# Head output normalised one step earlier, its row sums spread two steps earlier, in a two-layer transformer kernel

## The chip, the cores and the metric

The kernel runs on one core of a Trainium2 chip. The time is device time in microseconds (us) of one execution. The engines are named as the profile names them: PE (matrix multiply, with its weight loads as PEld), DVE (vector), ACT (scalar), POOL (GpSimd) and SP (which here only issues DMAs). The engines run side by side and order themselves by semaphores.

## The reference

Two layers work on 1024 tokens of 256 features. Layer 0 is attention with 16 query heads that share 4 key and value heads, then a mixture of 64 small experts. Layer 1 is a state-space mixer and a mixture of 8 experts. The change touches only the attention of layer 0:

```python
q = (x @ Wq.T).reshape(b, t, N_HEADS, HEAD_DIM).transpose(0, 2, 1, 3)
...
q = _qknorm(q, q_scale)
k = _qknorm(k, k_scale)
...
scores = jnp.einsum('bhtd,bhsd->bhts', q, k) * scale
causal = jnp.tril(jnp.ones((t, t), dtype=bool))
scores = jnp.where(causal, scores, jnp.finfo(scores.dtype).min)
attn = jax.nn.softmax(scores, axis=-1)
out = jnp.einsum('bhts,bhsd->bhtd', attn, v)
out = out.transpose(0, 2, 1, 3).reshape(b, t, N_HEADS * HEAD_DIM)
return out @ Wo.T
```

## The kernel before

**Heads, groups, steps.** The queries are halved: tokens 0 to 511 and 512 to 1023. A "head" m of the kernel is one query head on one half, so there are 32 of them. Four heads of one half make a phase, and two phases (the first half of the tokens, then the second) make a group g with one key and value head; there are four groups. Head m has four steps n = 4m to 4m+3, each of which scores 128 query rows against the keys that the causal mask leaves (1 to 4 blocks of 128 keys in a first-half phase, 5 to 8 in a second-half phase). So there are 128 steps with scores (n = 0 to 127) and some before and after. Group g has steps 32g to 32g+31, and what is said here of steps 32 to 63 repeats in the other groups, up to the ends.

**A software pipeline with fixed lags.** Each engine runs its own loop over n, and the order in it is that of the code. In step n:

- PE does scores(n) (two or one 512-wide pieces, each as three matmuls of high and low parts, lines 1203 to 1205, then the mask, line 1293), transposes of the probabilities of step n-2 (line 1301; a single fifth block goes a step later), one third of a value product (below), and then the projections and other "rotating" work of that step.
- The value product of head m, PV, is made in three parts in steps 4m+6, 4m+7 and 4m+8 (PVLAG = 6), all into one PSUM bank. Its first part in a second-half phase is the longest (four key blocks, 12 matmuls of 512 columns). Before the first part of head m+1, PE waits until head m's result has been read out.
- DVE does the row maximum (mx, line 855) and the bias (negb, line 860) of step n, the low parts of the probabilities (pT_lo, line 869), and low parts of queries, keys and values (qT_lo, kT_lo, v_lo) and sums.
- ACT does the high parts of the probabilities (pT_hi, line 574), the exponential of step n (prob, line 585), and copies of the rest.

**The head's output.** The reciprocals of the 4 row sums of head m (rinv, line 922) are made on DVE in step 4m+6. PE spreads them over a bank by four transposes (ps<-ident,rinv, line 1367) at the end of step 4m+8 (RLAG = 8), ACT copies them into r_sb (line 622), and DVE multiplies the PV bank by r_sb into o_f (line 913) in step 4m+9 (OLAG = 9), between negb and pT_lo of that step. ACT then makes oT_hi (line 647) at the end of its step 4m+9, and POOL subtracts for oT_lo (line 444).

**The three rotating banks.** Everything on PE but scores and PV is written to one of three PSUM banks in turn, in an order that `bank_plan` writes out from the lags: p (transposed probabilities of a step), kv, q and qt (projection of keys and values, projection of queries, their transposes, one of each for every 128 tokens), kt (transposed keys), r (the spread row sums) and y (output projection of two tiles, 24 matmuls, lines 1203 to 1205 with wo). Before it writes a bank PE waits, in `bank_free`, until the work placed three places earlier has been read: for p that is pT_lo, for qt it is qT_lo, both on DVE, for r it is ACT's r_sb. So the place of r in the order settles what the work after it waits for.

```python
kind, index = BANK_ORDER[place - 3]
if kind == "p":
    pe.wait_ge(pT_lo_done, index + 1)
elif kind == "r":
    pe.wait_ge(r_copied, index + 1)
```

**Normalisation of queries and keys.** Once in a phase DVE runs a chain of small instructions on [128, 20] tiles (`norm_part`, lines 837 to 846) spread over five steps, at the end of its step.

Of the kernel before, what the change touches and what calls it, by code (L numbers as in the profile page):

```python
# [9 lines left out]
ALU = mybir.AluOpType  # L10
# [30 lines left out]
STEPS = HEADS * 4  # L41
PHASE = 4 * HPG
PVLAG = 6
RLAG = 8
OLAG = 9
YLAG = 23
FIRST = -12
LAST = STEPS - PHASE + YLAG + 2
# [1 line left out]
NP = 3  # L50
# [3 lines left out]
PV_BANK = 6  # L54
# [12 lines left out]
def head_at(n, lag):  # L67

    m, r = divmod(n - lag, 4)
    return m if r == 0 and 0 <= m < HEADS else None  # L70
# [34 lines left out]
def norm_part_at(n):  # L105

    for half in range(PHASES):
        s = n - (FIRST if half == 0 else PHASE * (half - 1))
        part = s - (5 if half % 2 or half == 0 else 8)
        if 0 <= part < 5:  # L110
            return half, part
    return None


def bank_plan():

    order, at, groups, needed, first_unit, whole_head = [], {}, 0, {}, {}, {}
    for n in range(FIRST, LAST):
        row = at.setdefault(n, [])

        def take(kind, index, detail=None):
            row.append((kind, index, detail, len(order)))
            order.append((kind, index))
# [9 lines left out]
        for kind, index in projection_at(n):  # L133
            take(kind, index)
        m = head_at(n, RLAG)
        if m is not None:
# [26 lines left out]
def program(nc, x_d, w_attn_d, w_out_d, qk_scale_d, gate0_d, ffn0_d, c_d, wmod_d, const_d,  # L163
# [9 lines left out]
    with ctx:  # L173
# [113 lines left out]
        ps = ctx.enter_context(nc.psum_tensor("ps", [P, 8, 512], F32))  # L287
# [242 lines left out]
        def _(act):  # L530
# [36 lines left out]
            def probs_high(index, detail, place):  # L567
                k, u, j0, nb = detail
                m, g, c, h, qi = step_of(k)
                unit = UNIT_BASE[m] + u  # L570
                act.wait_ge(p_transposed, index + 1)
                if unit >= NUNITS:
                    act.wait_ge(pv_done, UNIT_FREE[unit - NUNITS])
                nc.scalar.activation(pT_hi[:, unit % NUNITS, 0:nb, qi * P:(qi + 1) * P],  # L574
                                     ps[:, ROTATING[place % 3], 0:nb * P].rearrange("p (j t) -> p j t", j=nb),
                                     ACT.Copy).then_inc(pT_hi_done, 1)

            def softmax_step(n):
                m, g, c, h, qi = step_of(n)
                w = blocks(n) * P  # L580
                pair = 2 * (n % 2)
                act.wait_ge(bias_ready, n + 1)
                if n >= 3:
                    act.wait_ge(p_transposed, STEP_TRANSPOSED[n - 3])
                nc.scalar.activation(prob[:, n % 3, 0:w],  # L585
                                     ps[:, pair:pair + 2, :].rearrange("p b k -> p (b k)")[:, 0:w], ACT.Exp,
                                     bias=negb[:, n % 2:n % 2 + 1], scale=rqs[:, 4 * c + qi, h:h + 1],
                                     accum_out=rsum[:, m % 2, qi:qi + 1]).then_inc(exp_done, 1)

            def keys_values(j, bank):  # L590
                act.wait_ge(kv_projected, j + 1)
                nc.scalar.activation(sqk[:], ps[:, bank, 0:HD], ACT.Square,
                                     accum_out=rs_in[:, 16 + j % 4:17 + j % 4]).then_inc(key_sums, 1)
                nc.scalar.activation(v_hi[:, j % 16, :], ps[:, bank, HD:2 * HD], ACT.Copy).then_inc(v_split, 1)
                act.wait_ge(key_sums, j + 1)

            def queries(j, bank):
                act.wait_ge(projected, j + 1)
                if j >= 1:
                    act.wait_ge(square_sums, j)  # L600
                nc.scalar.activation(sq[:], ps[:, bank, :], ACT.Square).then_inc(squares, 1)
                if j >= 2:
                    act.wait_ge(q_transposed, j - 1)
                nc.scalar.activation(q_f[:, j % 2, :], ps[:, bank, :], ACT.Copy).then_inc(q_copied, 1)

            def queries_high(j, bank):
                act.wait_ge(q_transposed, j + 1)
                t = j % NT
                nc.scalar.activation(qT_hi[:, :, t * P:(t + 1) * P],
                                     ps[:, bank, :].rearrange("p (h t) -> p h t", h=HPG),  # L610
                                     ACT.Copy, scale=qks[:, 0:1]).then_inc(qT_hi_done, 1)

            def keys_high(half, bank):
                act.wait_ge(k_transposed, half + 1)
                nc.scalar.activation(kT_hi[:, half % 3, :], ps[:, bank, :], ACT.Copy,
                                     scale=qks[:, 1:2]).then_inc(kT_hi_done, 1)

            def spread_sums(m, bank):
                act.wait_ge(r_spread, m + 1)
                if m >= 2:  # L620
                    act.wait_ge(o_normed, m - 1)
                nc.scalar.activation(r_sb[:, m % 2, :], ps[:, bank, :], ACT.Copy).then_inc(r_copied, 1)

            for n in range(FIRST, LAST):
                for kind, index, detail, place in BANK_AT[n]:
                    if kind == "p":
                        probs_high(index, detail, place)
                if 0 <= n < STEPS:
                    softmax_step(n)
                for kind, index, detail, place in BANK_AT[n]:  # L630
                    bank = ROTATING[place % 3]
                    if kind == "kv":
                        keys_values(index, bank)
                    elif kind == "q":
                        queries(index, bank)
                    elif kind == "qt":
                        queries_high(index, bank)
                    elif kind == "kt":
                        keys_high(index, bank)
                    elif kind == "r":  # L640
                        spread_sums(index, bank)
                m = head_at(n, OLAG)
                if m is not None:
                    act.wait_ge(o_normed, m + 1)
                    if m >= HPG and m % HPG == 0:
                        act.wait_ge(wo_done, 2 * (m // HPG))
                    nc.scalar.activation(oT_hi[:, m % HPG, :], o_f[:], ACT.Copy).then_inc(oT_hi_done, 1)  # L647
# [95 lines left out]
        def _(dve):  # L743
# [154 lines left out]
            def add_output(y, bank):  # L898
                dve.wait_ge(wo_done, y + 1)
                t0 = 2 * (y % 4)  # L900
                nc.vector.tensor_tensor(x[:, t0:t0 + 2, :], x[:, t0:t0 + 2, :],
                                        ps[:, bank, :].rearrange("p (r d) -> p r d", r=2), ALU.add).then_inc(y_added, 1)

            for n in range(FIRST, LAST):
                if 0 <= n < STEPS:
                    row_bias(n)
                m = head_at(n, OLAG)
                if m is not None:
                    dve.wait_ge(pv_done, NP * (m + 1))
                    dve.wait_ge(r_copied, m + 1)  # L910
                    if m >= 1:
                        dve.wait_ge(oT_lo_done, m)
                    nc.vector.tensor_tensor(o_f[:], ps[:, PV_BANK, :], r_sb[:, m % 2, :], ALU.mult).then_inc(o_normed, 1)
                for kind, index, detail, place in BANK_AT[n]:
                    if kind == "p":
                        probs_low(index, detail, place)
                m = head_at(n, RLAG - 2)
                if m is not None:
                    dve.wait_ge(exp_done, 4 * m + 4)
                    if m >= 2:  # L920
                        dve.wait_ge(r_spread, m - 1)
                    nc.vector.reciprocal(rinv[:, m % 2, :], rsum[:, m % 2, :]).then_inc(row_inv, 1)
                for kind, index, detail, place in BANK_AT[n]:
                    bank = ROTATING[place % 3]
                    if kind == "kv":
                        keys_values(index, bank)
                    elif kind == "q":
                        query_sums(index)
                    elif kind == "qt":
                        queries_low(index, bank)  # L930
                    elif kind == "kt":
                        keys_low(index, bank)
                    elif kind == "y":
                        add_output(index, bank)
                chain = norm_part_at(n)
                if chain is not None:
                    norm_part(*chain)
                if n == STEPS + 1:
                    dve.wait_ge(y_added, 4 * NG - 2)
                    row_stats(lambda t: x[:, t, :], range(4), link)  # L940
# [699 lines left out]
```

## Time and profile before

| what | value |
|---|---|
| median of 3 runs | 924.02 us (919.67 to 925.37) |
| the profiled execution | 921.18 us |
| its span, first to last instruction | 919.4 us |
| mean granted PE clock | 0.941 |
| attention, scores of step 0 to scores of step 127 | 49.96 to 488.65 us |

The profiled execution is the one that all rows come from; 1.8 us of its time lie outside the span. It was shorter than the median by 0.3%. The page gives sums over the whole span; the timeline gives each instruction's start and length, and in brackets how long the engine had been idle before it and what ended that.

### The profile page before, as it was taken

How to read it: one execution, taken by the hardware profiler on the slowest of the kernel's cores; microseconds unless marked ns; L12 is line 12 of the kernel's file. 1: busy time of each engine (PE TensorE's matmuls, PEld its weight loads, DVE VectorE, ACT ScalarE, POOL GpSimd, SP SyncE). 2: the span in 40 equal slices, each digit the busy share in tenths (PEclk: the TensorE clock that was granted, in tenths of full speed). 3: DMA queues.
4: the chain of work that ended last, by engine and by line, in shares of the span. 5: the costliest groups of instructions: out<-in, count | busy, mean ns of one | idle time of the engine just before them, and what ended most of it. 6: DMA issues, size and time to landing. Idle time of an engine off the chain costs nothing.

```text
span 919.4 us, 13272 instructions
## 1 busy us (share of the span) xinstructions
PE 790.6 (86%) x4582; PEld 646.2 (70%) x4582; DVE 565.3 (61%) x1317; ACT 418.9 (46%) x929; POOL 192.8 (21%) x145
## 2 busy tenths in 40 slices
PE   3787999989999899998998687999995347999992
PEld 3666788877888778887897566888884144666661
DVE  5647758677586775867766584656668962333333
ACT  3456757657577574775754312333332012333320
POOL 1005201142010430102301111332320103333310
PEclk9979999999999999999999688999997657999997
DMA  5000000100001000000000713333305311111104
GB/s 183 1 6 30 2 1 1 35 24 1 1 1 35 24 2 1 1 1 24 2 1 1 289 52 125 122 101 113 113 35 228 137 47 46 38 43 43 46 11 137
DMA packets 16752, 48.37 MB, mean 53 GB/s; under 512 B 2445, under 2 KB 7950, under 8 KB 15536
## 3 DMA queue, kind: packets, MB, share of 16 engines
q1 hardware_dynamic: 13440, 41.37, 12.9%
q0 software_dynamic: 2208, 5.12, 1.9%
q10 hardware_dynamic: 1040, 1.05, 0.4%
q8 instruction: 38, 0.62, 0.3%
q14 instruction: 26, 0.21, 0.1%
HBM read 43.07 MB, written 5.37 MB: 53 GB/s over the span
## 4 chain that ended last, share of the span: by engine, by line
PE 76%; DVE 14%; DMA 3%; ACT 3%; issue 2%; POOL 0%; SPq 0%; DVEq 0%; POOLq 0%; ACTq 0%
PE ps L1203 16%; PE ps L1204 16%; PE ps L1205 15%; PE ps L1527 9%; PE ps L1301 5%; PE ps L1545 4%; DVE mx L855 2%; DVE pT_lo L869 1%; PE ps L1367 1%; DVE stat L770 1%; PE ps L1213 1%; PE ps L1379 1%; PE ps L1537 1%; PE ps L1354 1%; DMA wbc<-combine 1%
## 5 line engine op out<-in xcount | busy, mean ns | idle before, releaser
L585 ACT ACTIVATE prob<-ps,negb,rqs 128x128 f32<-128x128 f32 (+7 forms) x128 | 106.7, 833 | 67.5 <-DVE negb L860 66.6
L574 ACT ACTIVATE pT_hi<-ps 128x512 fp32r<-128x512 f32 (+1 forms) x192 | 88.8, 491 | 64.5 <-PE ps L1301 58.2
L855 DVE TENSOR_REDUCE mx<-ps 128x1 f32<-128x128 f32 (+7 forms) x128 | 96.4, 753 | 26.1 <-PE ps L1293 24.6
L869 DVE TENSOR_TENSOR pT_lo<-ps,pT_hi 128x512 fp32r<-128x512 f32 (+1 forms) x192 | 99.8, 547 | 1.9 <-ACT pT_hi L574 1.8
L444 POOL TENSOR_TENSOR oT_lo<-o_f,oT_hi 128x512 fp32r<-128x512 f32 x32 | 41.3, 1290 | 281.8 <-ACT oT_hi L647 281.8
L1527 PE MATMUL ps<-wgu,xgT 128*128 x184 | 88.6, 605 | 1.0 <-ACT xgT L717 1.0
L1301 PE MATMUL ps<-ident,prob 128*128 128x128 f32 x576 | 86.1, 276 | 0.7 <-DVE qT_lo L889 0.4
L1203 PE MATMUL ps<-pT_hi,v_hi 128*128 128x512 f32 x192 | 72.9, 380 | 13.4 <-DVE pT_lo L869 13.4
L1203 PE MATMUL ps<-kT_hi,qT_hi 128*128 128x512 f32 (+1 forms) x192 | 70.0, 364 | 5.4 <-ACT prob L585 3.6
L1204 PE MATMUL ps<-kT_lo,qT_hi 128*128 128x512 f32 (+1 forms) x192 | 66.7, 347 | 0.0
L1205 PE MATMUL ps<-kT_hi,qT_lo 128*128 128x512 f32 (+1 forms) x192 | 66.5, 346 | 0.0
L1205 PE MATMUL ps<-pT_hi,v_lo 128*128 128x512 f32 x192 | 66.3, 345 | 0.0
L1204 PE MATMUL ps<-pT_lo,v_hi 128*128 128x512 f32 x192 | 66.2, 345 | 0.0
L1301 PEld LDWEIGHTS ps<-ident,prob 128*128 128x128 f32 x576 | 61.7, 141 | 2.6 <-DVE v_lo L878 0.9
L1203 PE MATMUL ps<-hT_hi,w_hi 128*128 128x512 f32 x136 | 55.6, 409 | 0.0
L734 ACT ACTIVATE th<-ps 128x512 f32<-128x512 f32 x23 | 13.7, 597 | 91.6 <-PE ps L1527 91.6
L1204 PE MATMUL ps<-hT_lo,w_hi 128*128 128x512 f32 x136 | 54.8, 403 | 0.0
L1205 PE MATMUL ps<-hT_hi,w_lo 128*128 128x512 f32 x136 | 54.5, 401 | 0.0
L960 DVE SCALAR_TENSOR_TENSOR fa<-th,ps 128x512 f32<-128x512 f32 x34 | 23.3, 685 | 49.2 <-ACT th L667 49.2
L667 ACT ACTIVATE th<-ps 128x512 f32<-128x512 f32 x34 | 20.3, 597 | 71.5 <-PE ps L1205 71.5
L1203 PE MATMUL ps<-wqkv_hi,hT_hi 128*128 128x512 f32 (+1 forms) x128 | 48.1, 376 | 5.0 <-DVE pT_lo L869 3.5
L1527 PEld LDWEIGHTS ps<-wgu,xgT 128*128 128x128 f32 x184 | 33.8, 195 | 25.7 <-issue 24.6
(255 smaller groups left out, 1971.0 us busy)
## 6 DMA issues: line engine op xcount, KB each, us to landing
wbc<-combine SPq DMA_DIRECT2D x16, 512.0 KB
wgu<-in_gate_up SPq DMA_DIRECT2D x8, 1024.0 KB, 12.3
w_raw<-in_ffn SPq DMA_DIRECT2D x17, 384.0 KB, 8.9
wdn<-in_down SPq DMA_DIRECT2D x1, 4096.0 KB, 17.4
wqkv_raw<-in_w_attn SPq DMA_DIRECT2D x4, 768.0 KB, 4.2
wo_raw<-in_w_out SPq DMA_DIRECT2D x4, 512.0 KB, 3.3
x<-in_x ACTq DMA_DIRECT2D x1, 1024.0 KB, 7.0
wmod<-in_wmod SPq DMA_DIRECT2D x1, 1024.0 KB, 9.8
```

The source lines that it names most:

```text
L444: nc.gpsimd.tensor_tensor(oT_lo[:, m % HPG, :], o_f[:], oT_hi[:, m % HPG, :], ALU.subtract).then_inc(oT_lo_done, 1)
L574: nc.scalar.activation(pT_hi[:, unit % NUNITS, 0:nb, qi * P:(qi + 1) * P], ps[:, ROTATING[place % 3], 0:nb * P].rearrange("p (j t) -> p j ...
L585: nc.scalar.activation(prob[:, n % 3, 0:w], ps[:, pair:pair + 2, :].rearrange("p b k -> p (b k)")[:, 0:w], ACT.Exp, bias=negb[:, n % 2:n % ...
L855: nc.vector.reduce_max(mx[:, i:i + 1], ps[:, pair:pair + 2, :].rearrange("p b k -> p (b k)")[:, 0:w], AX.X).then_inc(row_max, 1)
L869: nc.vector.tensor_tensor(pT_lo[dst], ps[:, ROTATING[place % 3], 0:nb * P].rearrange("p (j t) -> p j t", j=nb), pT_hi[dst], ALU.subtract). ...
L960: nc.vector.scalar_tensor_tensor(fa[:, hf, :], th[:, hf, :], 1.0, ps[:, 4 + 2 * hf, :], ALU.add, ALU.mult).then_inc(silu_done, 1)
L1203: nc.tensor.matmul(out, w_hi_, m_hi, start=start, stop=False, skip_group_check=True)
L1204: nc.tensor.matmul(out, w_hi_, m_lo, start=False, stop=False, skip_group_check=True)
L1205: return nc.tensor.matmul(out, w_lo_, m_hi, start=False, stop=stop, skip_group_check=True)
L1301: ins = nc.tensor.transpose(ps[:, ROTATING[place % 3], j * P:(j + 1) * P], prob[:, k % 3, (j0 + j) * P:(j0 + j + 1) * P], ident[:])
L1527: ins = nc.tensor.matmul(ps[:, bank, :], xgT[:, b % 2, kc, :], wgu[:, bass.ds(e, 1), c:c + H1].rearrange("p a c -> p (a c)"), start=(kc == ...
L1545: ins = nc.tensor.matmul(ps[:, 2 + b % 2, 0:D], hidT[:, b % 2, c, :], wdn[:, bass.ds(e, 1), c, :].rearrange("p a d -> p (a d)"), start=(c ...
```

## The change

RLAG goes from 8 to 6 and OLAG from 9 to 8. The four transposes of rinv, and r_sb, move from step 4m+8 to step 4m+6, and with them their place in the rotation of the three banks. rinv itself is made in step 4m+5 (RLAG - 1), before it was 4m+6 (RLAG - 2). The multiplication into o_f moves from the middle of DVE's step 4m+9 to the end of its step 4m+8, behind the rotating work of that step and ahead of `norm_part`. ACT's oT_hi stays where it was (OLAG + 1 = 9). No instruction is added or taken away.

```diff
-RLAG = 8
-OLAG = 9
+RLAG = 6
+OLAG = 8
...
-                m = head_at(n, OLAG)
+                m = head_at(n, OLAG + 1)
                 if m is not None:
                     act.wait_ge(o_normed, m + 1)
...
             for n in range(FIRST, LAST):
                 if 0 <= n < STEPS:
                     row_bias(n)
-                m = head_at(n, OLAG)
-                if m is not None:
-                    dve.wait_ge(pv_done, NP * (m + 1))
-                    dve.wait_ge(r_copied, m + 1)
-                    if m >= 1:
-                        dve.wait_ge(oT_lo_done, m)
-                    nc.vector.tensor_tensor(o_f[:], ps[:, PV_BANK, :], r_sb[:, m % 2, :], ALU.mult).then_inc(o_normed, 1)
...
-                m = head_at(n, RLAG - 2)
+                m = head_at(n, RLAG - 1)
...
                     elif kind == "y":
                         add_output(index, bank)
+                m = head_at(n, OLAG)
+                if m is not None:
+                    dve.wait_ge(pv_done, NP * (m + 1))
+                    dve.wait_ge(r_copied, m + 1)
+                    if m >= 1:
+                        dve.wait_ge(oT_lo_done, m)
+                    nc.vector.tensor_tensor(o_f[:], ps[:, PV_BANK, :], r_sb[:, m % 2, :], ALU.mult).then_inc(o_normed, 1)
                 chain = norm_part_at(n)
```

PE, from the last transposes of step 38 (qt of the eighth query tile) to the start of y in step 39, before; in brackets the semaphores waited for:

```order
L1354 MATMUL ps<-ident,q_f 128x128 x3
L1203 MATMUL ps<-kT_hi,qT_hi 128x512 [waits exp_done]
L1204 MATMUL ps<-kT_lo,qT_hi 128x512
L1205 MATMUL ps<-kT_hi,qT_lo 128x512
L1293 MATMUL ps<-mask_b,ident_b 128x128
L1301 MATMUL ps<-ident,prob 128x128 [waits exp_done,qT_lo_done]
L1301 MATMUL ps<-ident,prob 128x128
L1203 MATMUL ps<-pT_hi,v_hi 128x384 [waits pT_lo_done]
L1204 MATMUL ps<-pT_lo,v_hi 128x384
L1205 MATMUL ps<-pT_hi,v_lo 128x384
L1203 MATMUL ps<-wo_hi,oT_hi 128x256 [waits oT_lo_done,wo_ready,pT_lo_done]
```

The same place on PE after the change, which now begins behind qt with r:

```order
L1367 MATMUL ps<-ident,rinv 128x128 [waits row_inv,qT_lo_done]
L1367 MATMUL ps<-ident,rinv 128x128 x3
L1203 MATMUL ps<-kT_hi,qT_hi 128x512 [waits exp_done]
L1204 MATMUL ps<-kT_lo,qT_hi 128x512
L1205 MATMUL ps<-kT_hi,qT_lo 128x512
L1293 MATMUL ps<-mask_b,ident_b 128x128
L1301 MATMUL ps<-ident,prob 128x128 [waits exp_done,pT_lo_done]
L1301 MATMUL ps<-ident,prob 128x128
L1203 MATMUL ps<-pT_hi,v_hi 128x384 [waits pT_lo_done]
L1204 MATMUL ps<-pT_lo,v_hi 128x384
L1205 MATMUL ps<-pT_hi,v_lo 128x384
L1203 MATMUL ps<-wo_hi,oT_hi 128x256 [waits oT_lo_done,wo_ready,qT_lo_done]
```

With r between qt and p of step 39, each bank's turn moves on by one: r waits for qT_lo of the seventh tile, the transposes of step 39 wait for pT_lo of step 38 in place of a qT_lo, and y waits for qT_lo of the eighth tile, placed in step 38, in place of a pT_lo.

DVE, end of step 36 and step 37, before (rs_in<-sq is the last rotating work of step 36):

```order
L883 TENSOR_REDUCE rs_in<-sq 128x4 [waits squares]
L855 TENSOR_REDUCE mx<-ps 128x1 [waits scored]
L860 TENSOR_SCALAR negb<-mx,rqs 128x1 [waits exp_done,row_max]
L913 TENSOR_TENSOR o_f<-ps,r_sb 128x512 [waits oT_lo_done,r_copied,pv_done]
L869 TENSOR_TENSOR pT_lo<-ps,pT_hi 128x4x128 [waits pT_hi_done]
L889 SCALAR_TENSOR_TENSOR qT_lo<-ps,qks,qT_hi 128x4x128 [waits qT_hi_done]
L837 TENSOR_SCALAR rs_in<-rs_in 128x20 [waits square_sums,key_sums]
```

The same place on DVE after the change:

```order
L883 TENSOR_REDUCE rs_in<-sq 128x4 [waits squares]
L934 TENSOR_TENSOR o_f<-ps,r_sb 128x512 [waits oT_lo_done,r_copied,pv_done]
L855 TENSOR_REDUCE mx<-ps 128x1 [waits scored]
L860 TENSOR_SCALAR negb<-mx,rqs 128x1 [waits exp_done,row_max]
L869 TENSOR_TENSOR pT_lo<-ps,pT_hi 128x4x128 [waits pT_hi_done]
L915 RECIPROCAL rinv<-rsum 128x4 [waits r_spread,exp_done]
L889 SCALAR_TENSOR_TENSOR qT_lo<-ps,qks,qT_hi 128x4x128 [waits qT_hi_done]
L837 TENSOR_SCALAR rs_in<-rs_in 128x20 [waits square_sums,key_sums]
```

o_f moved ahead of mx and negb of step 37, and rinv of the next head moved in ahead of qT_lo.

## Rows read from the trace of the kernel before

**Rows 1.** Page, parts 1 and 2: busy time of engines, granted clock by slice.

```profile
PE 790.6 (86%) x4582; PEld 646.2 (70%) x4582; DVE 565.3 (61%) x1317; ACT 418.9 (46%) x929; POOL 192.8 (21%) x145
...
PEclk9979999999999999999999688999997657999997
```

**Rows 2.** Windows: the attention stretch; columns us, busy (x) by engine, clock, DMA.

```profile
50.00:490.00 440.00, 416.60 (x2729) 359.08 (x2729) 311.73 (x717) 286.17 (x674) 91.04 (x55) 0.99 0.03 10
```

**Rows 3.** Groups by line from 50 to 490 us: busy, mean ns, idle before.

```profile
L1203 PE MATMUL ps<-pT_hi,v_hi 128*128 128x512 f32 (+3 forms) x180 | 68.6, 381 | 12.4 <-DVE pT_lo L869 12.4
L1203 PE MATMUL ps<-wqkv_hi,hT_hi 128*128 128x256 f32 (+1 forms) x112 | 41.7, 372 | 4.0 <-DVE pT_lo L869 3.5 <-DVE v_lo L878 0.4
L1367 PE MATMUL ps<-ident,rinv 128*128 128x128 f32 x120 | 18.3, 275 | 0.0
L913 DVE TENSOR_TENSOR o_f<-ps,r_sb 128x512 f32<-128x512 f32 x30 | 20.4, 682 | 0.5
```

**Rows 4.** Timeline near 181 to 187 us: steps 37 to 39, four engines.

```profile
179.82 0.41 DVE L855 TENSOR_REDUCE mx<-ps 128x1 f32<-128x256 f32 x1
180.40 0.68 DVE L913 TENSOR_TENSOR o_f<-ps,r_sb 128x512 f32<-128x512 f32 x1
...
182.37 1.29 POOL L444 TENSOR_TENSOR oT_lo<-o_f,oT_hi 128x512 fp32r<-128x512 f32 x1 [14.61 <-ACT oT_hi L647]
182.47 1.21 DVE L837 TENSOR_SCALAR rs_in<-rs_in 128x20 f32<-128x20 f32 x1
...
184.65 0.28 DVE L869 TENSOR_TENSOR pT_lo<-ps,pT_hi 128x128 fp32r<-128x128 f32 x1
184.99 0.39 PE L1203 MATMUL ps<-wo_hi,oT_hi 128*128 128x256 f32 x1 [0.33 <-DVE pT_lo L869]
...
185.43 0.68 ACT L609 ACTIVATE qT_hi<-ps,qks 128x512 fp32r<-128x512 f32 x1
...
186.14 0.75 DVE L889 SCALAR_TENSOR_TENSOR qT_lo<-ps,qks,qT_hi 128x512 fp32r<-128x512 f32 x1 [1.13 <-ACT qT_hi L609]
```

**Rows 5.** Timeline near 162 to 164 us: step 33, DVE, then PE.

```profile
161.95 0.28 DVE L878 TENSOR_TENSOR v_lo<-ps,v_hi 128x128 fp32r<-128x128 f32 x1
...
163.32 1.28 DVE L869 TENSOR_TENSOR pT_lo<-ps,pT_hi 128x512 fp32r<-128x512 f32 x2
...
164.16 0.29 PE L1203 MATMUL ps<-wqkv_hi,hT_hi 128*128 128x256 f32 x1
```

**Rows 6.** Timeline of PE near 178 us: step 36 ends, step 37 begins.

```profile
178.39 0.60 PE L1367 MATMUL ps<-ident,rinv 128*128 128x128 f32 x4
178.75 0.36 PE L1203 MATMUL ps<-kT_hi,qT_hi 128*128 128x256 f32 x1
```

**Rows 7.** Timeline near 198 to 204 us: steps 43 to 46, DVE, then PE.

```profile
197.75 0.69 DVE L855 TENSOR_REDUCE mx<-ps 128x1 f32<-128x512 f32 x1 [0.61 <-PE ps L1293]
...
200.21 0.75 DVE L895 SCALAR_TENSOR_TENSOR kT_lo<-ps,qks,kT_hi 128x512 fp32r<-128x512 f32 x1 [1.19 <-ACT kT_hi L615]
...
203.90 0.50 PE L1203 MATMUL ps<-pT_hi,v_hi 128*128 128x512 f32 x1 [0.88 <-DVE pT_lo L869]
```

**Rows 8.** Timeline near 255 to 259 us: steps 57 to 59.

```profile
255.02 1.23 DVE L841 TENSOR_TENSOR rs_t<-rs_y 128x20 f32<-128x20 f32 x1
...
258.45 0.93 PE L1301 MATMUL ps<-ident,prob 128*128 128x128 f32 x7
...
259.08 0.19 ACT L585 ACTIVATION_READ_ACCUMULATOR prob<-ps,negb,rqs 128x1 f32 x1
```

**Rows 9.** Timeline near 501 to 505 us: the last head.

```profile
500.90 0.18 DVE L922 RECIPROCAL rinv<-rsum 128x4 f32<-128x4 f32 x1
...
501.22 0.62 PE L1367 MATMUL ps<-ident,rinv 128*128 128x128 f32 x4
...
502.57 0.69 DVE L913 TENSOR_TENSOR o_f<-ps,r_sb 128x512 f32<-128x512 f32 x1 [1.49 <-ACT r_sb L622]
...
505.32 0.39 PE L1203 MATMUL ps<-wo_hi,oT_hi 128*128 128x256 f32 x1 [1.32 <-POOL oT_lo L444]
```

## The prediction

> **What bounds the kernel now.** I read the page first. PE is busy for 790.6 of 919.4 us, more than any other engine, and where the change works, from 50 to 490 us, it is busy for 416.6 of 440 us at a granted clock of 0.99 [rows 1, 2]. So this stretch is PE's: a gain can come only out of PE's 23.4 us of idle time, and a loss comes from anything that makes PE wait more. The groups by line say what PE waits for. 12.4 us lie before the first matmul of a head's value product (PV) and 3.5 us before projections, and both are ended by DVE's pT_lo [rows 3]. Neither the four transposes of the row sums (idle before them 0.0) nor o_f (0.5) is waited for to speak of [rows 3]. So o_f is never late by itself. What counts is the 0.6 us that it takes in DVE's queue, what stands behind it there, and which bank wait PE meets once r stands elsewhere in the rotation.
>
> I then walked the timeline of one group of heads (steps 32 to 63), since PE's waits repeat in all groups, and asked at each: does the chain that ends it grow or shrink?
>
> **The three edits, priced.** No instruction is added, so the price is order alone.
>
> 1. *The transposes and their place on PE.* They take 0.36 to 0.38 us from start to next start (178.39 to 178.75, and 501.22 to 501.60 in the tail) [rows 6, 9]; I take 0.38. Moving them from the end of step 4m+8 to that of step 4m+6 makes all that PE does between these places 0.38 us later and nothing after it. While PE is the bound that is worth nothing. It costs 0.38 wherever PE's next wait is ended by a chain on DVE and ACT that starts between the two places, for the 0.38 saved later only becomes idle time.
> 2. *The banks.* r now takes its turn behind the work of step 4m+6. After it, PE waits for work placed one turn earlier or later than before, as the order shows for y.
> 3. *o_f and rinv on DVE.* o_f costs 0.60 from its start to the next (180.40 to 181.00). It leaves the place between negb and pT_lo and stands before mx and negb. For pT_lo, DVE's sum is the same. mx and negb, and behind them the exponential and ACT's queue, come 0.60 later, unless DVE idles before mx: then o_f is free, and pT_lo comes up to 0.60 earlier. rinv (0.17) only swaps places beside a wait for ACT; I take nothing for it.
>
> **The walk through steps 32 to 63.**
> - Step 33: PE's second kv projection starts at once on the first pT_lo (0.16 idle before its weight load), and DVE ran from v_lo (161.95) to there without a gap [rows 5]. The chain starts at the kv projection of step 32, now 0.38 later: +0.38.
> - Step 38, PV of head 8: the chain starts at the last query projection of step 36, which now has both that 0.38 and the r of head 7 ahead of it: 0.76 in all, +0.38 more. mx of step 37 (179.82) follows it and now also o_f: 0.76 + 0.60 = 1.36 later [rows 4].
> - Step 39, y: the largest term. y started at 184.99, ended by pT_lo of 184.65 [rows 4]. It will wait for qT_lo of the last query tile, which ended at 186.14 + 0.75 = 186.89. That qT_lo hangs on qT_hi (185.43), and this on the chain of negb and exponentials behind mx of step 37, with no slack in it: so 1.36 later, 188.25. PE's own time for y would be 184.99 + 0.76 + 0.38 = 186.13. So PE stands 2.1 us in steps 38 to 39, most of it first at the transposes of step 39, which wait for pT_lo of step 38 (184.65 + 0.28 + 1.36 = 186.29). +2.1.
> - Step 42, PV of head 9, the largest wait of before (1.6 us): DVE idled until y's last matmul, and everything from there to pT_lo, o_f included, is the same set in another order. 0.
> - Step 46, PV of head 10 (203.90): the chain starts at the scores of step 43 (mx at 197.75, ended by PE), runs over kT_lo (200.21, ended by ACT) and has 0.11 us of slack, at o_f [rows 7]. r now stands before step 43: 0.38 - 0.11 = +0.27.
> - Steps 49 to 51: o_f stands behind v_lo of step 48, delays mx of step 49 by some 0.3, and this runs on to the query transposes of step 51: +0.3. Step 53 is the one place where o_f falls into an idle gap of DVE and takes 0.6 from a wait, of which the shift of v_lo gives back 0.5: -0.1. Together +0.2.
> - Step 59: the second half of the transposes will wait for r_sb of head 13, which ACT can start only after the exponential of step 58 (259.08 + 0.19) and which takes 0.60: 259.87. PE is there at about 258.9 + 0.38 = 259.3 [rows 8]. At least +0.55, with the later mx of before +0.65.
>
> Sum of a full group: 0.38 + 0.38 + 2.1 + 0.27 + 0.2 + 0.65 = 4.0 us. The first group has no y in its first steps and waits there for DVE anyway; it pays only the last three terms, 1.1. The last has no projections in its second half: 3.1. In all 1.1 + 2 x 4.0 + 3.1 = 12.2.
>
> **The tail gives something back.** The last head's rinv was made only at 500.90, its transposes at 501.22, and o_f waited for r_sb until 502.57; PE then idled 1.32 for oT_lo until 505.32 [rows 9]. Now r_sb is ready early and o_f starts as PV ends, about 501.22 + 0.38 + 0.1 = 501.7. PE has that much less to idle: -0.8.
>
> Net +11.4: 921.18 + 11.4 = 932.6 us for an execution like the profiled one. The median is 0.3% above it, so I forecast 935 us; with half or one and a half of the walk's sum 929 to 941.
>
> **Where a rule of the skill meets a row.** rs_in of [128, 20] began at 182.47, 0.10 after POOL's oT_lo (182.37, 1.29), took 1.21 us and ended with it [rows 4]. It is on the chain to y, and rs_t at 255.02 does the same with 1.23 [rows 8]. The Trainium skill ("SBUF — State Buffer", section "SBUF: two separate sides") has it that VectorE and GpSimd share a port pair as an exclusive lock, which whoever starts first keeps for the whole instruction; the trace agrees. That makes the order of the two starts a rival.
>
> **Rivals.**
> - *DVE starts before POOL.* Both hang on the same qT_hi of step 37, rs_in over qT_lo and oT_lo over oT_hi, and were 0.10 apart. If rs_in starts first, as an early oT_hi or a late POOL would make it, the chain to y is 1.21 - 0.17 = 1.04 us shorter in three groups: -3.1, 929.5 for the profile, 932 as median. Against it: nothing in the edits changes the two distances from qT_hi. 12%.
> - *Only y's new bank counts.* The 0.38 and 0.60 shifts are absorbed by slack I overlooked. Then y alone pays 186.89 - 184.99 - 0.38 = 1.5 us in three groups, less the tail: +3.7, 928 as median. For it: the shifts are sums over long chains, this one is a single wait. 20%.
> - *The change pays (the other side).* The mechanism is the third edit: o_f leaves the place before pT_lo, on which PE waits for each PV, and falls into DVE's idle time before mx. Then each wait of PV shrinks by up to 0.60: 12 of the 16 first-half places have such a wait of 0.5 or more, and 3 in the projections, 15 x 0.6 = 9 us, with the tail -9.8, 914 as median. It decides from where DVE is idle for 0.6 us between its last rotating work of step 4m+8 and mx of 4m+9, and r's new bank is never late. Against it: DVE is idle so at step 53, and not at steps 33, 37 and 45. That y's wait is reached before qT_lo would have to be wrong too. 13%.
>
> **Chances and range.** The forecast has 55%. Its own range 929 to 941 and the two milder rivals, with 2 or 3 us for the spread of medians (919.67 to 925.37 in three runs), give 924 to 943; what is left out is the paying rival and some of the tails. A change of 1%, 9 us, is about what a measurement of this kernel tells from none: from 933.3 on it counts as slower. That is some three quarters of the forecast and a third of the first rival, and almost nothing of the second: 0.48. Faster by over 1% is most of the last: 0.11. Within 1%: 0.41.
>
> **What the new profile would show.** y in steps 39, 71 and 103 released by qT_lo, and the transposes before it by pT_lo, with some 2 us of PE idle; PV of head 8 waiting about 1.0 where it was 0.6; idle before the transposes of step 59 ended by r_sb; PE's idle time from 50 to about 500 us near 36 us; the idle before oT_lo's reader in the tail about 0.5. PE idle near 23 us would make the sum wrong, and PV waits of 0 to 0.3 in first-half phases would make the last rival right.

## The result, and the profile after the change

| | median | range, runs |
|---|---|---|
| before | 921.85 us | 919.55 to 925.37, 4 |
| after | 930.61 us | 927.72 to 936.24, 4 |

The ratio is 1.0125 with a 95% interval of 1.0072 to 1.0178: slower by 8.8 us, against 935 us forecast (range 924 to 943). The same two kernels in a later set of runs gave 933.24 against 918.97 us, ratio 1.0159 (1.0092 to 1.0226). The profiled execution of the changed kernel took 927.72 us, with a span of 925.9 us.

The page after, parts 1 and 2 (beside [rows 1]):

```profile
PE 787.7 (85%) x4581; PEld 643.8 (70%) x4582; DVE 564.5 (61%) x1317; ACT 420.7 (45%) x929; POOL 192.7 (21%) x145
...
PEclk9999999999999999999999788999997757999997
```

The engines do the same work. Span 6.5 us longer with PE 2.9 us less busy: the time is in PE's idle time. The windows say where; the first row is the stretch that is used below as a measure, from the start of the scores of step 6 to the start of the last addition of an output tile, the second the one of [rows 2] (columns as there):

```profile
62.73:516.11 453.38, 419.62 (x2753) 361.56 (x2751) 311.61 (x723) 283.33 (x652) 93.47 (x57) 0.99 0.03 10
50.00:490.00 440.00, 407.12 (x2668) 350.22 (x2667) 304.03 (x701) 281.45 (x660) 89.60 (x54) 0.99 0.03 10
```

From 50 to 490 us PE now idles 440.00 - 407.12 = 32.9 us (the same up to 500 us), where it was 23.4. The stretch itself took 440.81 us before (68.39 to 509.20) and takes 453.38 now: +12.6. The span grew by only 6.5, above all because this execution reached step 6 5.7 us earlier (62.73 against 68.39), as a second execution of the kernel before did too (last section).

Groups by line, 50 to 490 us, after (beside [rows 3]):

```profile
L1301 PE MATMUL ps<-ident,prob 128*128 128x128 f32 x542 | 82.5, 276 | 7.6 <-DVE pT_lo L869 2.8 <-DVE v_lo L878 2.3 <-ACT r_sb L622 1.4
L1203 PE MATMUL ps<-pT_hi,v_hi 128*128 128x512 f32 (+3 forms) x176 | 66.8, 379 | 12.8 <-DVE pT_lo L869 12.8
L1203 PE MATMUL ps<-wqkv_hi,hT_hi 128*128 128x256 f32 (+1 forms) x108 | 39.5, 366 | 3.9 <-DVE pT_lo L869 3.1 <-DVE v_lo L878 0.3
L1203 PE MATMUL ps<-wo_hi,oT_hi 128*128 128x256 f32 x112 | 33.0, 295 | 3.0 <-DVE qT_lo L889 3.0
L934 DVE TENSOR_TENSOR o_f<-ps,r_sb 128x512 f32<-128x512 f32 x29 | 19.8, 682 | 0.0
```

The reader sees a new wait: the output projection (wo_hi,oT_hi) waits 3.0 us in all for qT_lo, and the transposes of probabilities wait for pT_lo (2.8), for v_lo (2.3, in steps 19, 51 and 83) and for r_sb (1.4). PV's total (12.8) has hardly moved. The timeline of steps 37 to 39 shows the new waits one by one (beside [rows 4]):

```profile
175.59 0.68 DVE L934 TENSOR_TENSOR o_f<-ps,r_sb 128x512 f32<-128x512 f32 x1
...
176.19 0.41 DVE L855 TENSOR_REDUCE mx<-ps 128x1 f32<-128x256 f32 x1
...
177.50 0.50 PE L1203 MATMUL ps<-pT_hi,v_hi 128*128 128x512 f32 x1 [1.15 <-DVE pT_lo L869]
...
178.71 1.27 POOL L444 TENSOR_TENSOR oT_lo<-o_f,oT_hi 128x512 fp32r<-128x512 f32 x1 [15.88 <-ACT oT_hi L647]
178.82 1.19 DVE L837 TENSOR_SCALAR rs_in<-rs_in 128x20 f32<-128x20 f32 x1
...
180.99 0.28 DVE L869 TENSOR_TENSOR pT_lo<-ps,pT_hi 128x128 fp32r<-128x128 f32 x1
...
181.32 0.44 PE L1301 MATMUL ps<-ident,prob 128*128 128x128 f32 x2 [0.94 <-DVE pT_lo L869]
...
182.47 0.75 DVE L889 SCALAR_TENSOR_TENSOR qT_lo<-ps,qks,qT_hi 128x512 fp32r<-128x512 f32 x1 [1.21 <-ACT qT_hi L609]
...
183.28 0.39 PE L1203 MATMUL ps<-wo_hi,oT_hi 128*128 128x256 f32 x1 [0.99 <-DVE qT_lo L889]
```

o_f stands ahead of mx; PV of head 8 waits 1.15 us; in step 39 PE waits 0.94 for pT_lo and 0.99 for qT_lo, where it had 0.33 in all. Four more places, each of which a term of the sum named: scores of step 46 and PV of step 46, then the transposes of step 59 with the r_sb that ends their wait, then the tail (beside [rows 7 to 9]):

```profile
200.37 0.44 PE L1203 MATMUL ps<-kT_hi,qT_hi 128*128 128x384 f32 x1 [0.89 <-ACT prob L585]
...
202.03 0.55 PE L1203 MATMUL ps<-pT_hi,v_hi 128*128 128x512 f32 x1 [0.68 <-DVE pT_lo L869]
...
259.10 0.59 ACT L622 ACTIVATE r_sb<-ps 128x512 f32<-128x512 f32 x1
...
259.74 0.44 PE L1301 MATMUL ps<-ident,prob 128*128 128x128 f32 x2 [0.46 <-ACT r_sb L622]
...
509.46 0.69 DVE L934 TENSOR_TENSOR o_f<-ps,r_sb 128x512 f32<-128x512 f32 x1 [0.91 <-PE ps L1205]
...
512.23 0.39 PE L1203 MATMUL ps<-wo_hi,oT_hi 128*128 128x256 f32 x1 [0.67 <-POOL oT_lo L444]
```

**A part of the loss is PE's clock.** Windows after, then the windows of the kernel before that hold the same steps:

```profile
202.00:206.00 4.00, 3.97 (x14) 2.99 (x15) 1.27 (x5) 2.11 (x6) 3.38 (x3) 0.57 0.02 4
303.00:308.00 5.00, 4.00 (x22) 3.94 (x22) 2.43 (x7) 1.85 (x5) 0.00 (x0) 0.67 0.01 3
```

```profile
200.00:210.00 10.00, 8.75 (x61) 7.41 (x60) 7.16 (x18) 7.23 (x22) 9.28 (x6) 1.00 0.01 2
300.00:310.00 10.00, 9.56 (x80) 8.98 (x78) 6.50 (x23) 4.50 (x11) 0.32 (x1) 1.00 0.08 14
```

The seventh number is the clock. In this execution of the kernel before it was full all through the stretch. After, PE ran twice at its lower level (1.2 GHz of 2.4) for 3.4 us, once in step 46 behind the waits shown above, once in step 71 behind the two waits before y. What that costs is read from the repeats of the same steps at full clock: steps 68 to 72 took 16.79 us in this execution, steps 36 to 40 and 100 to 104 took 15.30 and 15.29, so 1.5 us; steps 44 to 48 took 9.39, 76 to 80 and 108 to 112 took 7.81, so 1.6 us. Without the two the stretch is 450.3 us, +9.5.

### The profile page after: what moved, and what is told of

The parts are those of the page before. It is cut to its first block, busy times and chain, and to the rows that moved or that the text cites. A ratio compares the mean times of both kernels' runs of the same rounds, so it can differ in the third digit from the quotient of the medians.

```text
span 925.9 us, 13272 instructions
## 1 busy us (share of the span) xinstructions
PE 787.7 (85%) x4581; PEld 643.8 (70%) x4582; DVE 564.5 (61%) x1317; ACT 420.7 (45%) x929; POOL 192.7 (21%) x145
## 4 chain that ended last, share of the span: by engine, by line
PE 67%; DVE 19%; issue 6%; ACT 5%; DMA 3%; POOL 0%; SPq 0%; DVEq 0%; ACTq 0%; POOLq 0%
PE ps L1203 14%; PE ps L1204 13%; PE ps L1205 13%; PE ps L1527 9%; PE ps L1545 4%; PE ps L1301 4%; DVE mx L855 4%; DVE o_f L934 2%; DVE pT_lo L869 1%; DVE stat L770 1%; PE ps L1213 1%; PE ps L1379 1%; PE ps L1537 1%; PE ps L1367 1%; DMA wbc<-combine 1%
## 5 line engine op out<-in xcount | busy, mean ns | idle before, releaser
L585 ACT ACTIVATE prob<-ps,negb,rqs 128x128 f32<-128x128 f32 (+7 forms) x128 | 106.6, 833 | 65.3 <-DVE negb L860 63.7
L960 DVE SCALAR_TENSOR_TENSOR fa<-th,ps 128x512 f32<-128x512 f32 x34 | 23.4, 688 | 49.1 <-ACT th L667 49.1
```

The lines of the kernel that those rows point to most:

```text
L585: nc.scalar.activation(prob[:, n % 3, 0:w], ps[:, pair:pair + 2, :].rearrange("p b k -> p (b k)")[:, 0:w], ACT.Exp, bias=negb[:, n % 2:n % ...
L960: nc.vector.scalar_tensor_tensor(fa[:, hf, :], th[:, hf, :], 1.0, ps[:, 4 + 2 * hf, :], ALU.add, ALU.mult).then_inc(silu_done, 1)
```

## The experiments

Executions differ in clock and start-up, so each kernel is judged by its stretch as defined above, less some 1.5 us for each 3.4 us at half clock in it, beside its measured ratio. The table takes the group of steps 32 to 63 (or the same steps of a later group where that one holds half clock) and gives what each kernel adds to the kernel before, from start of scores to start of scores. An example: steps 36 to 40 took 12.77 before and 15.30 after, so 2.53.

```
steps                32-36 36-40 40-44 44-48 48-52 52-56 56-60 60-64   sum
after                 0.43  2.53  0.04  0.25  0.25 -0.14  0.54 -0.21   3.7
e1_r_only             0.43 (1.9)  0.05  0.24 -0.37  0.00  0.21  0.03   2.5
e3_r_first            0.44  1.66  0.04  0.24  0.75 -0.11  0.53 -0.19   3.4
e4_r_first_o_old      0.44  1.06  0.05  0.24  0.12  0.00  0.21  0.05   2.2
e2_y_waits_tile       0.00  1.99  0.01  0.00  0.00  0.00  0.00  0.00   2.0
e6_r_late_at_y        0.43  0.59  0.46  0.24  0.26 -0.13  0.53 -0.19   2.2
e5_three_places       0.00  0.00 -0.58  0.00  0.00 -0.40  0.00  0.00  -1.0
```

(1.9): all three groups of e1 had half clock there, 3.42 us less 1.5.

```
kernel              stretch us  3.4 us pieces   less clock   ratio to before, 95%
                                at half clock (a piece of 6.8 us counts as two)
before                440.8       0               440.8
before, again         442.4       2 (one of 6.8)    440.8        -
after                 453.4       2               450.3        1.0125 (1.0072 to 1.0178)
after, again          454.9       3               450.2        1.0159 (1.0092 to 1.0226)
e1_r_only             454.0       4               447.8        1.0132 (1.0086 to 1.0178)
e2_y_waits_tile       449.8       2               446.8        1.0173 (1.0123 to 1.0223)
e3_r_first            454.4       4 (one of 6.8)  about 449.8       1.0189 (1.0127 to 1.0251)
e4_r_first_o_old      447.3       0               447.3        1.0118 (1.0076 to 1.0160)
e6_r_late_at_y        449.0       2               445.9        1.0100 (1.0029 to 1.0171)
e5_three_places       437.1       0               437.1        0.9963 (0.9928 to 0.9997)
```

For the pieces of 6.8 us the same repeats were used: before, again, took 91.63 us for steps 6 to 32 in place of 90.05, so 1.6 us. e3 took 5.0 us more than the kernel before there, with a piece of 6.8 and one of 3.4; after, e1 and e4 together give 1.9 without them (1.0 + 1.45 - 0.5), so these two cost some 3.0, and the one in steps 110 and 111 another 1.6. The ratios rest on four runs of each kernel (twelve of the last) and carry the start-up's spread of 5.7 us; the stretches are the finer measure. The first four experiments ran on one chip, where the kernel before had a median of 913.53 us, the others on one with 918.97 us.

### e1_r_only: the row sums moved, the normalisation at its old place

```diff
-RLAG = 8
+RLAG = 6
 OLAG = 9
...
-                m = head_at(n, RLAG - 2)
+                m = head_at(n, RLAG - 1)
```

> Only the spread row sums move (RLAG 6, reciprocals in step 4m+5); the multiplication into o_f stays between negb and pT_lo of step 4m+9. The stretch from the scores of step 6 to the last addition into x took 440.8 us before and 453.4 us in the changed kernel, 3 us of these in two stretches at half clock. My theory (r costs through its bank and through 0.38 us of shift, o_f through 0.6 us ahead of mx): y still waits for qT_lo, but 0.6 us less in each of three groups; the waits at steps 49 to 51 lose some 0.3, the wait at step 53 gets back 0.5 to 0.6. Stretch 448 to 450 us, without half clock: +8 over before. Rival (all of the loss is o_f ahead of mx): stretch back at 441. Rival (all is r): stretch as in the changed kernel, 450 to 451 without half clock.

Measured: 929.01 us (924.27 to 929.35), stretch 447.8 less clock, just below the 448 to 450 expected. The same places on PE in steps 38 and 39:

```profile
177.69 0.50 PE L1203 MATMUL ps<-pT_hi,v_hi 128*128 128x512 f32 x1 [1.15 <-DVE pT_lo L869]
...
180.91 0.44 PE L1301 MATMUL ps<-ident,prob 128*128 128x128 f32 x2 [0.61 <-DVE pT_lo L869]
...
182.87 0.39 PE L1203 MATMUL ps<-wo_hi,oT_hi 128*128 128x256 f32 x1 [0.99 <-DVE qT_lo L889]
```

The move of r alone keeps the wait for qT_lo whole (0.99) and that for pT_lo at 0.61 of 0.94. It makes 7.0 of the 9.5 us. The early o_f adds the rest: 0.6 in steps 36 to 40, 0.6 in steps 48 to 52 and 0.3 in steps 56 to 60, of which it gives 0.4 back in steps 52 to 56 and 60 to 64 and 1.0 at the end of the last group.

### e3_r_first and e4_r_first_o_old: r takes its turn ahead of the projections

e3 is the changed kernel with this edit, e4 is e1 with it. In step 38, r then stands before qt, and y waits for r_sb of head 8 in place of qT_lo.

```diff
+        m = head_at(n, RLAG)
+        if m is not None:
+            take("r", m)
         for kind, index in projection_at(n):
             take(kind, index)
-        m = head_at(n, RLAG)
-        if m is not None:
-            take("r", m)
```

> The changed kernel, but in steps 4m+6 the transposes of the row sums and their bank come ahead of the projections instead of behind them. y of steps 39, 71 and 103 then stands three places behind r and waits for r_sb, no longer for qT_lo of the last query tile; the transposes of step 39 still wait for pT_lo of step 38. My theory: y starts some 0.8 us earlier in three groups, stretch 2.4 us shorter than in the changed kernel (448 without half clock), PE idle in steps 38 to 39 down from 1.9 to 1.1 us. Rival (the bank of y is not what holds it, but DVE's chain as a whole): PE idle in step 39 stays at 1.9 us and the stretch at 450 to 451.

> Both of the above: row sums spread in step 4m+6 ahead of the projections, o_f at its old place. Step 39: both the transposes and y wait 0.6 us less than with o_f ahead of mx. If the two costs add: stretch 445 to 446 us, +4.5 over before, most of it the 0.38 us shifts at steps 33, 38, 46 and the wait for r_sb at step 59. If they don't add (one hides the other): 448, as with either edit alone.

Measured: e3 935.48 us (926.79 to 935.61), e4 925.91 us (923.93 to 927.24). In steps 36 to 40 the loss falls from 2.53 to 1.66 (e3) and from 1.9 to 1.06 (e4): the wait for qT_lo is gone, and what is left in front of the transposes of step 39 is the wait of DVE's queue, with o_f (e3), then without (e4):

```profile
191.24 0.44 PE L1301 MATMUL ps<-ident,prob 128*128 128x128 f32 x2 [0.94 <-DVE pT_lo L869]
```

```profile
186.61 0.44 PE L1301 MATMUL ps<-ident,prob 128*128 128x128 f32 x2 [0.62 <-DVE pT_lo L869]
```

But steps 48 to 52 lose 0.5 more than with r at the end (0.75 against 0.25, 0.12 against -0.37), so the group's sum falls by only 0.3. The order of banks is one term of several, and a turn that is better in step 38 is worse in step 50. Both stretches missed what was expected: 449.8 where 448 was (e3), 447.3 where 445 to 446 was (e4). They agree with each other, though: r ahead of the projections gives 0.5 us with either place of o_f, and the early o_f costs 2.5 us with either place of r.

### e2_y_waits_tile: the kernel before, with the wait of y alone

```diff
                     elif kind == "y":
                         bank_free(place)
+                        if index in (2, 6, 10):
+                            pe.wait_ge(qT_lo_done, 2 * index + 12)
                         output_rows(index, bank)
```

> The kernel before with one wait added on PE: y of steps 39, 71 and 103 also waits for qT_lo of the last query tile of its group, as the new order of banks has it. Nothing else moves. If the added wait is paid in full: 186.89 less 184.99 = 1.9 us in each of three groups, stretch 440.8 + 5.7 = 446.5. If DVE and ACT use the pause to get ahead (shorter waits of PV at steps 42 and 46): 1 to 4 us of it come back, 442 to 445. A half-clock stretch after the pause would add 1.5 us each.

Measured: 929.19 us (926.68 to 935.10), stretch 446.8 less clock, where 446.5 was expected if the wait is paid in full. y of step 39 waits (the view calls it issue; the wait that was added is the only edit), and in the two later groups the clock falls behind it:

```profile
182.20 0.36 PE L1203 MATMUL ps<-wo_hi,oT_hi 128*128 128x256 f32 x1 [2.34 <-issue]
```

```profile
300.00:304.00 4.00, 4.00 (x23) 4.00 (x23) 1.39 (x4) 0.87 (x2) 0.00 (x0) 0.57 0.02 4
419.00:424.00 5.00, 5.00 (x32) 5.00 (x32) 2.02 (x5) 0.87 (x2) 0.00 (x0) 0.66 0.01 3
```

Each of the three waits costs 1.99 us and nothing of it comes back: the rest of the table's row is zero. This also shows that such a wait can bring the clock down. Nothing but a wait was added to a kernel that had no half clock at these places in either execution, and it fell at two of the three.

### e6_r_late_at_y: the changed kernel, three heads' row sums back at their old place

```diff
+LATE = (8, 16, 24)
+def row_sums_at(n, ahead=0):
+    m = head_at(n, RLAG - ahead)
+    if m is not None and m not in LATE:
+        return m
+    m = head_at(n, 8 - ahead)
+    return m if m in LATE else None
...
-        m = head_at(n, RLAG)
+        m = row_sums_at(n)
```

> The changed kernel, but the row sums of heads 8, 16 and 24 are spread in step 4m+8 as before (all other heads stay at 4m+6). So at steps 38 and 39 the turns of the banks are those of before, y waits for pT_lo again, while o_f stays ahead of mx of step 37. My theory (the bank turn costs 2.1 us in each of three groups, 1.5 of it once o_f's shift is left in): PE idle at step 39 falls from 1.94 to some 0.7 to 1.0 us, stretch from 450.3 (without half clock) to 446 to 447. Rival (the wait only moves to the next reader of DVE's late chain): idle at steps 38 to 42 together stays within 0.5 us of the changed kernel's, stretch 449 to 450.

The reciprocals of these three heads are made in step 4m+7, one later than in the kernel before. Measured: 926.18 us (924.39 to 932.42), stretch 445.9 less clock, just below the 446 to 447 expected. PE's only wait in step 39:

```profile
181.51 0.39 PE L1215 MATMUL ps<-wo_hi,oT_hi 128*128 128x256 f32 x1 [0.92 <-DVE pT_lo L881]
```

Three turns of 32 in the rotation make 4.4 of the 9.5 us. Steps 36 to 40 fall from 2.53 to 0.59, of which 0.4 is paid again in steps 40 to 44, where r now takes its 0.38.

### e5_three_places: the kernel before, with the parts that should pay

o_f of heads 8, 16 and 24 goes from the middle of step 4m+9 to step 4m+8 ahead of y's addition, o_f of heads 3, 11 and 19 to the end of step 4m+8, and the row sums of the last head alone move up by two steps.

```diff
+                m = head_at(n, OLAG - 1)
+                if m in (8, 16, 24):
+                    head_output(m)
                 for kind, index, detail, place in BANK_AT[n]:
...
                         add_output(index, bank)
+                m = head_at(n, OLAG - 1)
+                if m in (3, 11, 19):
+                    head_output(m)
                 chain = norm_part_at(n)
```

> The kernel before with o_f moved only where DVE idles, and without moving any bank's turn but the last: o_f of heads 8, 16 and 24 in step 4m+8 ahead of the addition of y (DVE idled 1.97 us there for y), o_f of heads 3, 11 and 19 at the end of step 4m+8 (DVE idled 0.5 us before mx), and the row sums of the last head spread in step 4m+6. My theory: the waits of PE at steps 42, 74, 106 fall from 1.62 to 1.0, those at steps 21, 53, 85 from 1.17 to 0.7, the tail gives 0.8 to 1.0; stretch 440.8 - 1.8 - 1.4 - 0.9 = 436.7. Rival (PE's waits are ended by something else than DVE's queue): stretch 439.5 to 441, the tail alone. Against the kernel before 0.4 to 0.5% faster, at the edge of what timing tells.

Measured: 914.89 us (910.02 to 919.18, twelve runs) against 918.97: ratio 0.9963, just clear of 1, and a stretch of 437.1, 3.7 us below the kernel before (436.7 was expected). It beats both kernels. PV of head 9 (step 42), which waited 1.6 us in every other kernel:

```profile
190.08 0.50 PE L1220 MATMUL ps<-pT_hi,v_hi 128*128 128x512 f32 x1 [1.02 <-DVE pT_lo L877]
```

DVE idles before y's end in step 40; an o_f that falls there costs nothing and leaves pT_lo's way free.

### e7_changed_again and e8_before_again: the two kernels once more

> The changed kernel again, unedited, on this chip: the waits of PE at each step should repeat to 0.05 us, and the places of half clock need not. Stretch 450.3 plus 1.5 for each half-clock stretch in it. If the half-clock stretches belong to fixed places of the program, they are at the same steps (47 and 71) again; if they fall at random, at others or none.

> The kernel before again, unedited: stretch 440.8, no half clock between step 6 and the end of attention. The time from the start to the scores of step 6 was 68.4 us in one profile of it and 62.7 in that of the changed kernel; if that is a matter of the execution and not of the kernel, either may come.

Measured: after 933.24 us (931.80 to 935.62), before one execution of 914.24 us. The waits repeat: in the changed kernel, steps 100 to 104 take 15.29 us again, steps 32 to 36 17.17 and steps 76 to 80 7.81. The places where the clock falls repeat in part. In the second execution of the changed kernel it falls in steps 46 and 71 again (1.97 and 1.91 us into step 46, 4.59 and 4.56 us into step 71), and behind y of step 39 besides, where it had not:

```profile
183.00:188.00 5.00, 4.01 (x21) 3.78 (x20) 2.43 (x7) 2.01 (x5) 0.00 (x0) 0.66 0.02 3
203.00:208.00 5.00, 4.33 (x17) 2.96 (x17) 2.40 (x8) 2.94 (x8) 4.37 (x3) 0.67 0.01 3
306.00:311.00 5.00, 4.52 (x25) 4.52 (x26) 2.10 (x7) 1.27 (x4) 0.00 (x0) 0.66 0.01 3
```

So these falls are tied to places of the program, but a place doesn't bring one in every pass: steps 78 and 110 had none in either execution. The kernel before had none from step 12 on again, but one piece of 6.8 us at 72.6 us, in steps 10 and 11, where none was expected.

## Why the prediction was right

Its time and its cause held: no work was added, the order alone made PE wait, and the largest term was the bank that y meets. Term by term, forecast and then undisturbed measurement, in us:

```
step 33                          +0.38    +0.43
steps 38 and 39 (0.38 + 2.1)     +2.48    +2.53
step 42                           0        +0.04
step 46                          +0.27    +0.25
steps 49 to 53                   +0.2     +0.1
step 59                          +0.65    +0.54
steps 60 to 63                    0       -0.21
a full group                     +4.0     +3.7
first group / last group         +1.1 / +3.1    +1.0 / +2.1
tail                             -0.8     -1.0
net                              +11.4    +9.5
```

- **The walk.** It followed each chain to the wait that it ends, and those waits are in the new trace: y released by qT_lo, the transposes before it by pT_lo, together 1.93 us, PV of head 8 at 1.15 (forecast about 1.0), r_sb in front of step 59's transposes, 0.67 in the tail (about 0.5). PE's idle time from 50 us on is 32.9 up to 490 and up to 500 us, where the forecast said near 36.
- **Where it was too high.** The last group was priced at 3.1, as a full group without its second half. Up to step 112 it cost 3.2, and then 1.1 came back: 0.5 in steps 112 to 116, where PE's wait before PV of step 114 (0.32 us before) is gone, and 0.5 in steps 120 to 127. e1 and e4, with o_f at its old place, get nothing back in steps 112 to 116. So the early o_f pays there, in the way of the third rival, and the walk didn't go there. The 0.2 of steps 60 to 63 is the same kind: only the kernels with every o_f early (after, e3, e6) have it.
- **Where it was right by luck.** The first group's 1.0 against 1.1 is not the sum of the three terms named. 0.4 of it came in steps 6 to 12, which the forecast put at nothing: with r gone from its turn there, the transposes of step 8 wait 0.64 us for qT_lo, a wait that no term had. The terms of steps 17 to 21 came to 0.0 in place of 0.2, that of step 27 to 0.5 in place of 0.65, and 0.2 was given back behind it.
- **What it lacked.** The clock. 3.1 us of the profiled execution's loss, 4.7 us of the second one's, are pieces at half clock behind the new waits. The forecast of 935 was nevertheless 4.4 us above the median: 1.9 by its sum, and 2.4 that it allowed between the profiled execution and the median. The execution that it counted from had the long start-up of the last section, which stands against the clock's share; that the two nearly cancel is luck.
- **The rivals.** "Only y's new bank counts" is out: e2 is that case, and costs 6.0 us of stretch where the changed kernel costs 9.5. Its price per wait was also too low (1.5 for 1.99), as it left out that the wait for qT_lo is whole at the old place. "The change pays" holds for a few places only; e5 takes six of these and the tail and gains 3.7 us, and even with the 1.0 us that the early o_f gives back in the last phase they stay far below that rival's 9.8. "DVE starts before POOL" didn't occur: POOL's oT_lo began at 178.71, rs_in at 178.82, and rs_in took 1.19 us. In all ten traces the six small instructions of this kind that start just behind an oT_lo take 1.19 to 1.23 us, where the others take 0.14 to 0.18. The rule of the Trainium skill ("SBUF — State Buffer", section "SBUF: two separate sides") of an exclusive lock, held by whoever starts first, agrees with all sixty; no trace here shows the other order, with POOL waiting.

**Shown and not shown.** The runs show the shares: r's move 7.0 us and o_f's 2.5 (e1 beside after, and again e4 beside e3); of the 9.5 together, 4.4 for three turns of r before y. That 1.5 us go with a piece at half clock is read from repeats of the same steps. That the waits bring the clock down is shown by e2 for y. For the pieces in steps 46 and 47 it is read from counts: the kernels with the old place of r (both executions of before, e2, e5) had none in 16 passes of these steps and their repeats (14, 78 and 110 in place of 46), those with r moved had 7 in 24. PE's waits there are 0.89 and 0.68 us in place of 0.37 and 0.88. Which of the two matters wasn't tried.

## What to carry to other kernels

In a fixed rotation of banks, moving one entry changes what every later entry waits for; list for each the releaser before and after, and walk from there to the next wait that is already late, because a shift of 0.38 us costs 0.38 at each of them and nothing between. An instruction moved earlier pays only where its engine is idle, so move it head by head, not by one lag for all: the lag for all lost 9.5 us, six heads and the tail chosen from the trace gained 3.7. And a wait of some 2 us on PE can cost 1.5 us more than its length, at some places and in some passes.

## What the runs showed of the hardware

**PE's clock can fall behind short waits.** In the middle of attention, with PE busy for over 90% of the stretch, the granted clock went to its lower level for 3.4 us right behind waits of 1.6 to 2.3 us in one step: behind y it did so in 8 of 12 passes with such a wait (after, after again, e1, e2), and in none of those with 0.3 to 1.1 us there (before twice, e3, e4, e5, e6). A wait of that length isn't enough: PV of steps 42, 74 and 106 waits 1.61 to 1.62 us in nine of the ten traces, and in none of these 27 passes did the clock fall. Before y's wait of step 39, PE had waited 1.15 us (0.63 in e2) in step 38, before that of step 42 not at all in step 41; whether this is what tells them apart wasn't tried. The rows show what it does to a matmul; at half clock in step 46 of the changed kernel, starts are 0.43 us apart and each takes 0.63, where the same shape at full clock has 0.24 and 0.40 (178.08 less 177.84 in step 38):

```profile
202.38 0.63 PE L1204 MATMUL ps<-pT_lo,v_hi 128*128 128x512 f32 x1
202.81 0.63 PE L1205 MATMUL ps<-pT_hi,v_lo 128*128 128x512 f32 x1
```

The Trainium skill ("TensorE: Matmul & The Clock Gate", section "A second HAM failure mode: psum-queue depth-cycling") tells of a kernel in which short idle times between groups of matmuls bring the clock down again and again; these traces agree in that the clock falls behind short waits and comes back, though rarely: no piece to four pieces in 440 us.

**The start-up has two lengths, in either kernel.** Step 6 was reached at 62.7 to 63.7 us in seven executions and at 68.1 to 68.7 in three (before 68.39, before again 62.74). Part of it is a stretch of slow matmuls near 24 to 31 us. The same matmul of the kernel before, in its first and in its repeated execution:

```profile
30.24 0.63 PE L1203 MATMUL ps<-wqkv_hi,hT_hi 128*128 128x512 f32 x1
30.67 0.63 PE L1204 MATMUL ps<-wqkv_lo,hT_hi 128*128 128x512 f32 x1
```

```profile
26.46 0.40 PE L1203 MATMUL ps<-wqkv_hi,hT_hi 128*128 128x512 f32 x1
26.70 0.39 PE L1204 MATMUL ps<-wqkv_lo,hT_hi 128*128 128x512 f32 x1
```

These are the durations of half and of full clock, though the clock's records give 1.00 for both windows:

```profile
20.00:31.00 11.00, 10.03 (x37) 8.71 (x36) 7.38 (x11) 4.55 (x10) 2.14 (x1) 1.00 0.00 0
```

```profile
20.00:31.00 11.00, 10.03 (x62) 8.98 (x61) 9.25 (x17) 6.67 (x17) 2.01 (x1) 1.00 0.01 2
```

In the same 11 us the one execution gets 37 matmuls done and the other 62. Of the 6.9 us between these two executions (921.18 and 914.24), 5.7 lie ahead of step 6; the piece of 6.8 us takes 1.6 back, and 2.9 lie behind the stretch. That the spread of this kernel's medians is in good part that of its start is read from the profiled executions alone. For comparing two of them, the stretch leaves the start out.
